# Score matmuls of two heads issued in turn on two row strips: a fused mLSTM, attention and MoE block on one core

**Profile.** One profiled execution on the slowest core, in us unless ns is written; L12 is line 12 of the kernel. 1 busy time (PEld: TensorE's weight loads), 2 busy tenths in 40 slices (PEclk: granted clock), 3 DMA queues, 4 the chain that ended last, 5 costly groups with the idle time before them and its releaser, 6 DMA issues.

```text
span 732.4 us, 13324 instructions
## 1 busy us (share of the span) xinstructions
PE 597.5 (82%) x3738; PEld 482.0 (66%) x3739; DVE 452.7 (62%) x1449; ACT 329.3 (45%) x861; POOL 272.7 (37%) x274
## 2 busy tenths in 40 slices
PE   5678999999999989899998999842313999999960
PEld 4356876767757667588767687531213999999960
DVE  7425373674858759646858764475554667676745
ACT  3263345446364466343454533434412555555530
POOL 7201024131242325610742616243562444444440
PEclk9576588999999899865989955655555999999995
DMA  7800000000000000000000000000112122222219
GB/s 163 240 2 1 0 1 1 1 0 1 1 1 1 1 0 16 15 1 1 29 1 13 20 1 30 0 15 15 34 51 65 52 68 63 67 65 64 64 30 339
DMA packets 34576, 28.13 MB, mean 38 GB/s; under 512 B 6823, under 2 KB 30265, under 8 KB 34528
## 3 DMA queue, kind: packets, MB, share of 16 engines
q1 hardware_dynamic: 24288, 16.45, 8.1%
q0 software_dynamic: 4352, 8.47, 3.5%
q10 hardware_dynamic: 5888, 2.62, 1.3%
HBM read 16.36 MB, written 11.67 MB: 38 GB/s over the span
## 4 chain that ended last, share of the span: by engine, by line
PE 59%; DVE 13%; issue 7%; DMA 7%; POOL 6%; ACT 6%; SPq 1%; DVEq 1%; POOLq 0%; ACTq 0%
PE pS L847 9%; PE pO L866 8%; PE pO L1069 5%; PE pG L783 5%; POOL expert_rows L1751 3%; PE pS L1056 3%; PE pO L857 2%; PE pA L1056 2%; DVE x_tok L1349 2%; DVE cacc L1185 2%; PE pG L945 2%; PE pG L813 2%; PE pA L840 2%; PE pA L843 2%; PE pA L841 2%
## 5 line engine op out<-in xcount | busy, mean ns | idle before, releaser
L847 PEld LDWEIGHTS pS<-qT,xact 32*128 32x128 f32 x512 | 72.9, 215 | 32.9 <-issue 30.0
L847 PE MATMUL pS<-qT,xact 32*128 32x128 f32 x512 | 86.7, 316 | 0.0
L866 PE MATMUL pO<-vext,PT 128*128 128x33 f32 x512 | 78.9, 304 | 3.6 <-DVE PT L1244 3.6
L866 PEld LDWEIGHTS pO<-vext,PT 128*128 128x128 f32 x512 | 76.4, 228 | 8.0 <-DVE PT L1244 4.7
L1751 POOL DMA_INDIRECT expert_rows<-xrow,slot x64 | 65.9, 1029 | 36.1 <-issue 15.9
L541 ACT ACTIVATE D<-pA 128x512 f32<-128x512 f32 x64 | 37.9, 594 | 83.2 <-PE pA L843 82.6
L1743 POOL TENSOR_TENSOR var<-var,mhalf 128x16 f32<-128x16 f32 x16 | 49.4, 3090 | 62.4 <-DVE var L1276 61.9
L1743 POOL TENSOR_TENSOR rs<-rs,mhalf 128x4 f32<-128x4 f32 x16 | 16.4, 1022 | 140.6 <-DVE rs L1362 85.7
L1244 DVE TENSOR_TENSOR PT<-pS,D 128x512 f32<-128x512 f32 x64 | 44.0, 687 | 27.2 <-PE pS L847 20.2
L706 ACT ACTIVATE sz<-pA,b1f 128x128 f32<-128x128 f32 x144 | 41.2, 369 | 30.5 <-PE pA L1056 30.5
L706 ACT ACTIVATE sx<-pS,b1f 128x128 f32<-128x128 f32 x144 | 41.2, 369 | 30.1 <-PE pS L1056 30.1
(11 more groups left out here) (323 smaller groups left out, 1373.4 us busy)
## 6 DMA issues: line engine op xcount, KB each, us to landing
vs<-expert_rows SPq DMA_DIRECT2D x36, 65.0 KB, 1.8
vext<-expert_rows SPq DMA_DIRECT2D x36, 65.0 KB
x_tok<-in_x SPq DMA_DIRECT2D x8, 256.0 KB, 6.4
w<-in_L_ffn_W SPq DMA_DIRECT2D x1, 2048.0 KB, 10.1
w<-in_L_ffn_W SPq DMA_DIRECT2D x8, 256.0 KB, 7.1
xT<-expert_out SPq DMA_DIRECT2D x4, 512.0 KB, 5.2
out<-x_tok ACTq DMA_DIRECT2D x8, 256.0 KB, 6.3
expert_rows<-xrow,slot POOLq DMA_INDIRECT x64, 2.3
```

The source lines that it names most:

```text
L847: last = mm(pS[h % 2][:, P * b:P * b + P], xact2[t % 2][q:q + DH, f, b, :], qT2[t % 2][q:q + DH, f, b, :], start=True, stop=True)
L866: last = mm(pO[b // 2][:, o:o + DE], PT[:, h % 2, b, :], vext2[t % 2][:, b, h, :], start=False, stop=(h % HPH == HPH - 1), skip_group_chec ...
```

**Starting point.**

| what | value |
|---|---|
| time, median of 3 runs | 745.35 us (740.99 to 765.18) |
| profiled execution, first to last instruction | 732.4 us |
| PE busy | 597.5 us (82%) |
| PE weight loads busy | 482.0 us (66%) |
| DVE busy | 452.7 us (62%) |
| ACT busy | 329.3 us (45%) |
| POOL busy | 272.7 us (37%) |
| mean granted PE clock | 0.811 |

**Computes.**

```python
logD = jnp.where(mask, M + ig[..., None, :], -jnp.inf)
m = jnp.max(logD, axis=-1, keepdims=True)
D = jnp.exp(logD - m)
Cmat = jnp.einsum('bhid,bhjd->bhij', qh, kh) * D
norm = jnp.maximum(jnp.abs(Cmat.sum(-1, keepdims=True)), jnp.exp(-m))
h_cell = jnp.einsum('bhij,bhjd->bhid', Cmat / (norm + EPS), vh)
```

**Change tried.** On an even head `head` issues, behind its exponents, the scores of that head and of the next one: image by image, first the even head on its strip into `pS[0]`, then the odd head on the next strip into `pS[1]`. An odd head's slot holds its three exponent matmuls alone. As the pair writes both banks, it waits until `weighted` counts every head ahead of the pair, where a single head waited for all but the last one. The number of instructions is the same.

```diff
             def head(t, h):
 
-                f, q = h // HPH, DH * (h % HPH)
                 if h == 0:
                     pe.wait_ge(sem("parts_ready"), t + 1)
                     taken(pe, t, "q1")
...
-                after(pe, "weighted", NH * t + h - 1)
+                if h % 2 == 0:
+                    scores(t, h)
+
+            def scores(t, h):
+
+                after(pe, "weighted", NH * t + h)
                 for b in range(B):
-                    last = mm(pS[h % 2][:, P * b:P * b + P], xact2[t % 2][q:q + DH, f, b, :],
-                              qT2[t % 2][q:q + DH, f, b, :], start=True, stop=True)
-                last.then_inc(sem("scores_ready"), 1)
+                    for k in range(2):
+                        f, q = (h + k) // HPH, DH * ((h + k) % HPH)
+                        last = mm(pS[k][:, P * b:P * b + P], xact2[t % 2][q:q + DH, f, b, :],
+                                  qT2[t % 2][q:q + DH, f, b, :], start=True, stop=True)
+                        if b == B - 1:
+                            last.then_inc(sem("scores_ready"), 1)
```

**Outcome.** New time over old: 0.971, so faster.

The changed kernel takes 716.33 us (median of 4 runs, 716.08 to 716.69). The kernel before took 750.86 us beside it (median of 4 runs, 740.99 to 765.18). The ratio on record, 0.971 with a 95% interval of 0.964 to 0.978, compares fast runs alone, without those more than 1.5% above the fastest of the same kernel; the two medians as they stand give 0.954, and the fastest run of before that is listed gives 0.967. So the kernel is faster, by 2.9% at the most cautious of these, where the forecast was 741 us and no difference that can be told. As a time, 716.33 lies 6 us under the low end of the range; as that ratio of the 745.35 shown before, 723.5, just inside it. The profiled run took 716.47 us, with a span of 714.7.

What follows compares the result with a forecast made beforehand. At half clock PE alone was taken to bound; at full clock PE, DVE and ACT with little slack. Five full-clock steps +5, the others -9, sum -4: 745.35 to 741 us, own range +-12, whole range 722 to 773.

Steps and rivals of the forecast that it cites:

- choice of 1.19 us: Length of one pair's score matmuls at full clock: one block of 1.08 us plus one more place of 0.11.
- rival in which strips take turns: Score pairs: the strips never overlap, a pair takes 1.99 us instead of 1.19; total 769 us, chance 0.20.
- a drain at each change: Score pairs: each change of strip drains the array, a pair takes 2.9 us; total about 797 us, chance 0.05.
- walk: Step 4 followed place by place with the old trace's durations from an unmoved start at 260.77; step 4 gets 2.0 us longer.
- 0.75 late (bounds 0 and 1.2): Gate rows in step 4: ACT's copy run starts 1.2 us late, less 0.44 us idle in it.
- 1 us each: Average lengthening taken for each of the five full-clock steps (1, 2, 3, 4, 6): +5 us, bounds 0 and +10.
- the clock is not in the sum: Whole loop: clock changes left out of the -4 us; one long half-clock stretch put at about 10 us, either way.
- five steps that I called full-clock: Steps 1, 2, 3, 4 and 6, where PE, DVE and ACT hand work over with little slack: +5 us.
- three others: Steps 0, 5 and 7, at half clock for all or part: -2, -1.5 and -5.5 us, together -9.
- own signs of being wrong: Trace after: pairs don't wait, a pair lasts over 1.6 us, or long half-clock stretches of steps 5 and 7 come or go.
- milder gain: Milder form of the faster rival: step 5 stays at full clock, -10 us, 731; gains of ten or more together 0.16.
- the waits don't bind: Faster rival: PE is the bound everywhere, 32 pairs save 42 us, 703 us; gains of ten or more together 0.16.

Runs made afterwards that it cites:

- other pairs: Changed kernel with pairs (1,2), (3,4), (5,6) and head 7 with head 0 of the next chunk, (3,4) and the routed rows' transpose also moved: 693.21 us.

**Why the prediction was right or wrong.**

**What a pair costs: right.** The choice of 1.19 us, which it called its weakest, was nearly the measurement: from a pair's start to the next matmul are 1.09 us (270.03 to 271.12), the lower bound of 1.08. The rival in which strips take turns is out by the trace itself, and so is that of a drain at each change. The statement of the Trainium skill on packs of row tiles ("TensorE: Matmul & The Clock Gate", Part 3: one matmul's time and some 4 ns for each further tile) fits this better than my extra place of 0.11: 16 matmuls take 1.16 us and 8 take 1.15.

**The waits: right in place.** Three of four even slots wait, the longest of step 4 in front of pair (0,1), 2.71 us for the 3.0 foretold. Step 4 after began 4.42 us later (264.76; its first exponent matmul started at 260.34 before). Less that, the walk against the trace:

| place in step 4 | walk | measured |
|---|---|---|
| pair (2,3) starts | 265.81 | 265.61 |
| pair (4,5) starts | 277.88 | 277.57 |
| gate rows | 286.22 | 285.35 |
| pair (0,1) starts | 302.39 | 301.43 |
| values of head 7 | 303.58 | 302.52 |

The row that is off is the gate rows, "0.75 late (bounds 0 and 1.2)": they were 0.1 early. Pair (4,5) itself ended 0.4 earlier than in the walk, so ACT's run of copies began 0.8 late and not 1.2 (283.87 less 4.42, against 278.67). And the run had more room than the one gap of 0.44 us that the walk counted: before, it has three more, 1.07 us with that one; after, one of 0.36 is left. What came late at its head was not late at its end.

```profile
278.67 0.38 ACT L485 ACTIVATE ktok<-pG 128x256 f32<-128x256 f32 x1 [1.40 <-PE pG L794]
...
279.37 0.39 ACT L492 ACTIVATE vext<-pG 128x256 f32<-128x256 f32 x1 [0.24 <-PE pG L798]
...
279.98 0.38 ACT L485 ACTIVATE ktok<-pG 128x256 f32<-128x256 f32 x1 [0.15 <-PE pG L794]
...
280.67 0.38 ACT L492 ACTIVATE vext<-pG 128x256 f32<-128x256 f32 x1 [0.24 <-PE pG L798]
```

All that follows is 1 us better for it, so step 4 grew by 1.0 us and not 2.0. The sign of the five steps at full clock was right: each grew.

What the walk through step 4 did not show is steps 1 and 2. The longest waits of the loop are there, 3.55 and 4.24 us, and not at pair (0,1) but at (2,3), where step 4 has 1.20. In step 2 `weigh` of head 1 waits for ACT, before and after the change, so it did not come earlier when head 1's scores did. Before, first head 2's scores and that `weigh`; after, the `weigh` and the pair:

```profile
166.96 1.15 PE L847 MATMUL pS<-qT,xact 32*128 32x128 f32 x8
169.24 0.69 DVE L1244 TENSOR_TENSOR PT<-pS,D 128x512 f32<-128x512 f32 x1 [0.40 <-ACT D L541]
...
164.62 0.69 DVE L1251 TENSOR_TENSOR PT<-pS,D 128x512 f32<-128x512 f32 x1 [0.40 <-ACT D L541]
165.36 2.08 PE L853 MATMUL pS<-qT,xact 32*128 32x128 f32 x16 [4.24 <-DVE PT L1251]
```

From the step's first exponent matmul (162.57 before, 157.95 after) that `weigh` starts 6.67 us in both times, and the pair 3.0 us later than head 2's scores did. "1 us each" for steps 1 and 2 was too small for this reason at least.

**The sum: wrong, in "the clock is not in the sum" and in the price of steps 1 to 3.** The five steps that I called full-clock gave +17.8 for +5, the three others -34.8 for -9. Steps 4 and 6, of which step 4 kept its clock (0.93 and 0.94), gave +1.0 and +0.8, about what I took for each; steps 1 to 3 gave 16 us together while their clock fell by 0.06 to 0.16. In steps 0, 5 and 7 the clock rose by 0.13 to 0.17, and they gave four times the estimate. I had kept the clock of one trace of before, with its stretches of 31, 31 and 37 us at half clock, and allowed 12 us about it in either direction. Of my own signs of being wrong one came: the long stretch of step 5 went, and that of step 7 shrank from 37 to 17 us. That the net of -17 in the loop still has the sign of -4 is in part luck, as both terms came out some four times as large.

The sum also moved the median by what the span moved, as if the 13 us between them lay outside the span. But where both are listed they differ by 1.8 us (716.47 and 714.7 after; 766.16 and 764.4 before), so the traced execution of before was simply some 11 us faster than the median of 745.35.

How much of the gain is the clock? The timed runs list their mean clock. The kernel before, next to the experiments, took 724.87 us at 0.827, 732.77 at 0.813, 741.55 at 0.802, 749.86 at 0.793 and 766.16 at 0.767: a line on which 0.01 of clock is worth 6.9 us (41.3 us over 0.060), and the other runs of before that list a clock lie within 4 us of it. At the changed kernel's 0.82 that line gives 730 us, and the changed kernel takes 716. So, as an estimate, about 13 us are the change at an equal clock (the sum said 4), and the other 21 us to before's median of 750.86 are the clock. The mean clock is itself moved by the change, so the split is not shown by a run of its own. What the traces show is less half clock in shorter stretches, 123 us of the loop against 140 and 152, and four runs within 0.6 us. Why the paired scores leave the clock higher stays open.

**The rivals.** The milder gain ("step 5 stays at full clock", 731) pointed at the clock, for one step where it was three, and with too small a chance; it did not see that steps 1 to 3 would lose clock. That the waits don't bind was refuted: 30.1 us of them stand in the trace, the same pairs issued further on are 8.8 us faster, and other pairs, which wait 5.1 us, 23 us. The turn-taking rival had the sign right and half the size: 50 us and not 28. The difference, again, goes with the clock (0.785 to 0.806 in its runs).

**What to carry to other kernels.**

Small matmuls on 32 partitions that use different row strips ran side by side when they were issued in turn, one or two at a time (always into different banks here; one bank was not tried); behind each other they mostly didn't. Pairing also changes which bank a block waits for, and in each step that wait has to be looked up anew, as another engine may set it: pair those blocks whose banks were freed longest ago, and put the pair where the queue has nothing urgent behind it. Where the matrix engine's clock changes in the loop, one trace's clock is not a constant to compute with: look at the clock of every timed run, and price a wait by what it does to the clock as well.

**What had not been expected of the hardware.**

- Two strips share nothing that shows: loads and matmuls of both run at the pace of one alone, at full clock (1.16 us for 16, 1.15 for 8) and at half (2.08 and 2.07).
- The engine starts a second strip's matmuls while the first still has some queued, if not many: 1.16 us when images alternate, 1.26 by twos, 1.71 head behind head.
- The kernel before spreads over 724.87 to 766.16 us with its mean clock, 0.827 to 0.767; the changed one over 0.6 us (one set of four runs).
- The trace after lacks 32 matmul records (3706 for 3738): the last exponent matmul of every odd head (L842 has 32 records for 64 weight loads). So their exponentials show an unknown releaser; PE's busy time of 543.3 us is too low by some of that.
